# Graph edge counts in a GNN kernel: five groups in one pass of twenty fixed slots and one engine loop

## The chip, the cores and the metric

The kernel runs on one core of one Trainium2 chip. The metric is the device time of one execution in microseconds (us). The engines are named as in the profile: PE is TensorE, PEld its weight loads, DVE VectorE, ACT ScalarE, POOL GpSimd, SP SyncE, which here only issues DMAs. A name with a q at its end (DVEq) is the sequencer of that engine.

## The reference

The input is x (1250 nodes, 1024 features) and 40000 edges (src, dst), sorted by dst. One graph convolution is followed by one block of mixture-of-experts attention with a feed-forward network. The change concerns the graph convolution alone:

```python
edge_index = jnp.stack([src, dst])
x = x + _L0_gnn_ref(_layernorm(x, axis=-1), edge_index, L0_gnn_W, L0_gnn_b)
...
ei = jnp.concatenate([edge_index, jnp.stack([self_idx, self_idx], axis=0)], axis=1)
row, col = (ei[0], ei[1])
h = jnp.einsum('nd,od->no', x, W) + b
deg = jnp.zeros((num_nodes,), dtype=h.dtype).at[row].add(1.0)
deg_inv_sqrt = deg ** (-0.5)
norm = deg_inv_sqrt[row] * deg_inv_sqrt[col]
msg = norm[:, None] * h[col]
out = jax.ops.segment_sum(msg, row, num_segments=num_nodes)
```

## The kernel before

**The counts.** The edges become a dense 1250 by 1250 matrix of counts, so that the sum over the edges is a matrix product. The 1250 nodes are 10 tiles of 125 (`NT`, `T`), and the destinations of a tile are five groups of 25 (`VB`, `WD`); there are 50 groups, called windows in the code. The edges lie in 320 chunks of 125 (`NCH`), one edge per partition. For one chunk, DVE writes a one-hot row of 256 for the low byte of src (line 883, from `edges`) and a one-hot row of 128 for the key, made of dst and of the high part of src (line 885, from `keys`). PE multiplies the two and adds the product to the group's sums in PSUM (line 1541, `count`). One such pair and its matmul is called a slot here. As dst is sorted, a group touches a short run of chunks. Where the run begins and how long it is depends on the data. A short preparation on DVE and PE (lines 834 to 872) works it out and writes it to `plan`; both engines read it into registers with `value_load` (line 559, `plan_of`).

Each group has 4 fixed slots (`SLOTS`) and then an engine loop (`Fori`) of `rounds` times 4 slots. In the data of this case `rounds` is 1 for all 50 groups, so that there are 8 slots for each group, 40 for each tile and 400 in all. The fixed slots use buffers 0 to 3, those of the loop buffers 4 to 7. Each buffer has a semaphore `hot_used`: DVE waits on it before it writes the buffer again, and PE raises it with each count.

**What runs beside the counts.** The program of every engine is one queue in written order. While PE counts tile b it also turns that tile's normalised rows (`turn_tile`, line 1532, 8 transposes) and multiplies the tile before it with the weights of the graph layer (`transform(b - 1)`, lines 1551 and 1557: two bias matmuls and 48 matmuls in four parts of 12). The parts stand behind the counts of groups 0, 1, 2 and 3:

```python
parts = {0: range(0, 2), 1: range(2, 4), 2: range(4, 6), 3: range(6, KD)}
```

DVE makes the low half of the turned tile (`low_of_turned`, line 877), the reciprocal for the normalising (`scale_of_tile`, line 906), adds the self edges to the counts of the tile before (`add_self`, line 896, which waits for them to come back from DRAM) and makes their low half (`a_low`, line 901, which waits for `a_high`). ACT copies each group's sums out of PSUM (`take_window`, line 1253), makes the high half of the turned tile (line 1219), the statistics of the next tile (`tile_statistics`, lines 1238 to 1244), the high half of the counts (`a_high`, line 1258) and the copy of the transform's result out of its two banks (`keep_raw`, line 1227, which waits for `h_ready`, the end of `transform`). POOL splits the weights in 8 steps while the first tile is counted (lines 677 to 683), and normalises one tile's rows (line 726). SP stores the counts of a tile in DRAM when they are all out of PSUM, waits for that and loads them back in another shape (`sums_in`).

After the tenth tile PE runs `transform(NT - 1)`, waits for the last `a_low` and multiplies the counts with ones (line 1598, the degrees). From there on nothing is touched by the change.

Of the kernel before, what the change touches and what calls it, by code (L numbers as in the profile page):

```python
# [5 lines left out]
ALU = mybir.AluOpType  # L6
ACT = mybir.ActivationFunctionType
# [30 lines left out]
RING = (0, 1, 2, 5)  # L38
# [33 lines left out]
C_UPPER = C_LOW + 1  # L72
C_ID10 = C_UPPER + NW
# [32 lines left out]
def build(nc, x, src, dst, dst_rows, wg, bg, wsel, wqkv, wo, w1, b1, w2, rowvecs, ctab, gtab, rtab, out):  # L106
    ctx = ExitStack()

    def sb(name, shape, dt, where=None):
        return (where or ctx).enter_context(nc.sbuf_tensor(name, shape, dt))  # L110
# [4 lines left out]
    with ctx:  # L115
# [58 lines left out]
        plan = sb("plan", [1, 3 * NW], I32, gnn)  # L174
# [14 lines left out]
        hot_src = [h_hi[:, 1 + s // 4, s % 4 * SRC_LOW:(s % 4 + 1) * SRC_LOW] for s in range(2 * SLOTS)]  # L189
        hot_key = [h_hi[:, 3, s * PITCH:(s + 1) * PITCH] for s in range(2 * SLOTS)]  # L190
# [99 lines left out]
        hot_used = [sem(f"hot_used{s}") for s in range(2 * SLOTS)]  # L290
# [243 lines left out]
        def window_sums(w):  # L534

            return ps[:, RING[w % len(RING)], 0:SRC_LOW]

# [19 lines left out]
        def plan_of(engine, w):  # L557

            return [engine.value_load(plan[0:1, row * NW + w:row * NW + w + 1], min_val=least, max_val=most)  # L559
                    for row, least, most in ((0, 0, NCH - 1), (1, 1, NCH // SLOTS), (2, 0, NW * (NCH // SLOTS)))]  # L560

        @block.sync
        def _(sp):
            sp.dma_start(gconst[:, :], gtab).then_inc(const_in, 16)
            sp.dma_start(consts[:, :], ctab).then_inc(const_in, 16)
            sp.dma_start(b1c[:, :], b1).then_inc(b1_in, 16)
            sp.dma_start(rows_i[:, :, :], dst_rows).then_inc(edges_in, 16)
            sp.dma_start(edges_i[:, 0, :], src).then_inc(edges_in, 16)
            sp.dma_start(edges_i[:, 1, :], dst).then_inc(edges_in, 16)

# [4 lines left out]
            for b in range(NT):  # L575
# [4 lines left out]
                sp.wait_ge(window_out, VB * (b + 1))  # L580
# [243 lines left out]
        def _(dve):  # L824
# [13 lines left out]

            high = keys[:, 0, 0:NCH].bitcast(I32)
# [9 lines left out]
            dve.wait_ge(spans_spread, 1)  # L849
            least = ps[0:NW, 6, 0:NCH]  # L850
# [21 lines left out]
            dve.tensor_copy(plan[:, :], ps[0:1, 5, 0:3 * NW]).then_inc(plan_ready, 1)  # L872
# [35 lines left out]
            for s in range(SLOTS):  # L908
                dve.sem_inc(hot_used[SLOTS + s], ONE)
            dve.wait_ge(plan_ready, 1)  # L910
            block_keys(0)
            scale_of_tile(0)
            following = plan_of(dve, 0)
            for w in range(NW):
                b, v = w // VB, w % VB
                first, rounds, before = following
                for s in range(SLOTS):
                    if w:
                        dve.wait_ge(hot_used[s], w)
                    one_hot(s, first + s, v, b % 2)  # L920
                if w + 1 < NW:
                    following = plan_of(dve, w + 1)
                with dve.Fori(0, rounds) as i:
                    for s in range(SLOTS):
                        column = nc.s_assert_within(
                            first + SLOTS * (i + 1) + s, 0, ECOLS - 1,
                            skip_runtime_bounds_check_because="rounds ends at most 7 chunks after the last")
                        dve.wait_ge(hot_used[SLOTS + s], before + i + ONE)
                        one_hot(SLOTS + s, column, v, b % 2)
                if v == 0 and b + 1 < NT:  # L930
                    block_keys(b + 1)
                if v == 2:
                    low_of_turned(b, 0, 6)
                if v == 3 and b + 1 < NT:
                    scale_of_tile(b + 1)
                if v == 3 and b >= 1:
                    add_self(b - 1)
                if v == 4 and b >= 1:
                    a_low(b - 1)
# [269 lines left out]
        def _(act):  # L1209
# [37 lines left out]
            def take_window(w):  # L1247

                act.wait_ge(window_counted, w + 1)
                if w // VB >= 2:  # L1250

                    act.wait_ge(a_out, 32 * (w // VB - 1))
                act.activation(sums_out[:, w // VB % 2, w % VB, :], window_sums(w)[0:T], ACT.Copy).then_inc(window_out, 1)
# [9 lines left out]
            for w in range(NW):  # L1263
                b, v = w // VB, w % VB
                take_window(w)
                if v == 1:
                    high_of_turned(b, 0, 6)
                if v == 2 and b + 1 < NT:
                    tile_statistics(b + 1)
                if v == 3 and b >= 1:  # L1270
                    a_high(b - 1)
                if v == 4 and b >= 1:
                    keep_raw(b - 1)
# [231 lines left out]
        def _(pe):  # L1505
# [7 lines left out]
            for a in range(2):  # L1513
                for j in range(CPR):
# [7 lines left out]
            pe.matmul(ps[0:1, 5, NW:2 * NW], walk[:, 6:7], gconst[0:NW, C_ID10:C_ID10 + NW], start=True, stop=True)  # L1522
            pe.matmul(ps[0:1, 5, 2 * NW:3 * NW], walk[:, 6:7], gconst[0:NW, C_UPPER:C_UPPER + NW],
                      start=True, stop=True).then_inc(walk_turned, 1)
# [15 lines left out]
            def count(s, w, start):  # L1540
                pe.matmul(window_sums(w), hot_key[s], hot_src[s], start=start, stop=False, skip_group_check=True)\
                    .then_inc(hot_used[s], 1)
# [20 lines left out]
            parts = {0: range(0, 2), 1: range(2, 4), 2: range(4, 6), 3: range(6, KD)}  # L1563
            pe.wait_ge(zeros_ready, 1)
            following = plan_of(pe, 0)
            for w in range(NW):
                b, v = w // VB, w % VB
                rounds, before = following[1:]
                if w >= len(RING):

                    pe.wait_ge(window_out, w - len(RING) + 1)
                for s in range(SLOTS):
                    pe.wait_ge(hot_ready, SLOTS * before + SLOTS * w + s + 1)
                    count(s, w, s == 0)
                if w + 1 < NW:
                    following = plan_of(pe, w + 1)
                with pe.Fori(0, rounds) as i:
                    for s in range(SLOTS):
                        pe.wait_ge(hot_ready, SLOTS * before + SLOTS * i + SLOTS * (w + 1) + s + 1)
                        count(SLOTS + s, w, False)  # L1580

                pe.matmul(window_sums(w)[:, 0:1], no_keys, iota16[:, 0:1], start=False, stop=True, skip_group_check=True)\
                    .then_inc(window_counted, 1)
                if v == 0:
                    turn_tile(b, 0, xb[:, b % 2, :], 6)
                if v == 0 and b == 1:
                    pe.wait_ge(wg_split, 1)
                    pe.wait_ge(bias_rows_ready, 1)
                if v in parts and b >= 1:
                    transform(b - 1, parts[v])  # L1590
# [347 lines left out]
```

## Time and profile before

| what | value |
|---|---|
| median of 3 executions | 3139.75 us (3137.66 to 3141.16) |
| profiled execution, its own time | 3141.18 us |
| span of the profiled execution | 3139.4 us |
| mean granted clock of TensorE | 0.982 of full speed |
| PE, DVE, ACT, POOL busy | 92%, 62%, 42%, 15% of the span |

The span runs from the first to the last instruction; the time of the execution has 1.78 us more around it. The busy shares are means over stages of different kinds: the counts, which the change is about, take from 34 to 320 us, a tenth of the span, and the other nine tenths are attention and the feed-forward network.

### The profile page before, as it was taken

The page shows a single profiled execution, that of the slowest core. Times are in us where ns is not written, and L with a number is a line of the kernel's source. Part 1 is how long each engine was busy: PE and PEld are TensorE (multiplying, and loading weights), DVE is VectorE, ACT ScalarE, POOL GpSimd, SP SyncE. Part 2 cuts the span into 40 slices and gives each one's busy share as a digit, 9 for nine tenths or more (in the row PEclk, how much of TensorE's full clock was granted, in tenths as well). Part 3 has the DMA queues.
Part 4 walks back from the last instruction along what each step waited for, and adds up shares of the span by engine and source line. Part 5 has one row for each costly group of instructions (what it writes and reads, how often), then busy time and mean ns, then how long its engine had stood idle before and what let it go on. Part 6 is the DMA issues. An engine that isn't in the chain of part 4 may idle for free.

```text
span 3139.4 us, 54815 instructions
## 1 busy us (share of the span) xinstructions
PE 2882.3 (92%) x20307; PEld 1637.7 (52%) x20307; DVE 1947.5 (62%) x4489; ACT 1307.8 (42%) x2611; POOL 470.8 (15%) x336
## 2 busy tenths in 40 slices
PE   2777886999999999999999999999999999999988
PEld 1444444555555565656565655555555555555544
DVE  7666576565656566565656565656565656565775
ACT  1222443353534444444435353535262626262453
POOL 6000103111111111111101010102020202020330
PEclk9988998999999999999999999999999999999999
DMA  3221225220202121212111111111121212020344
GB/s 106 66 70 57 59 74 122 51 76 22 73 25 70 29 66 33 62 36 59 44 51 48 47 53 43 52 43 52 43 63 32 68 28 71 24 75 20 89 97 118
DMA packets 94393, 181.76 MB, mean 58 GB/s; under 512 B 8451, under 2 KB 56119, under 8 KB 94013
## 3 DMA queue, kind: packets, MB, share of 16 engines
q1 hardware_dynamic: 46170, 120.90, 12.8%
q10 hardware_dynamic: 43794, 41.93, 5.7%
q0 software_dynamic: 4176, 15.49, 2.4%
q8 instruction: 168, 2.75, 0.4%
q14 instruction: 85, 0.69, 0.1%
HBM read 161.00 MB, written 22.40 MB: 58 GB/s over the span
## 4 chain that ended last, share of the span: by engine, by line
PE 70%; DVE 13%; ACT 8%; issue 5%; DVEq 2%; ACTq 1%; DMA 1%; POOL 0%; SPq 0%; POOLq 0%
PE ps L1686 24%; PE ps L1718 21%; PE ps L1703 7%; PE ps L1781 3%; ACT pT L1400 3%; ACT p L1398 2%; PE ps L1766 2%; PE ps L1858 2%; PE ps L1747 2%; DVE v L1072 2%; PE ps L1767 2%; PE ps L1557 1%; DVEq L559 1%; PE ps L1836 1%; DVE h_hi L883 1%
## 5 line engine op out<-in xcount | busy, mean ns | idle before, releaser
L1686 PE MATMUL ps<-wo_hi,og_hi 128*128 128x512 f16 x1312 | 497.7, 379 | 3.0 <-DVE arena L1106 1.5
L1686 PE MATMUL ps<-wo_hi,og_lo 128*128 128x512 f16 x1312 | 497.1, 379 | 0.0
L1686 PE MATMUL ps<-wo_lo,og_hi 128*128 128x512 f16 x1312 | 497.1, 379 | 0.0
L1718 PE MATMUL ps<-wqkv_hi,xT_hi 128*128 128x512 f16 x1280 | 485.8, 379 | 0.0
L1718 PE MATMUL ps<-wqkv_lo,xT_hi 128*128 128x512 f16 x1280 | 485.6, 379 | 0.0
L1718 PE MATMUL ps<-wqkv_hi,xT_lo 128*128 128x512 f16 x1280 | 485.5, 379 | 0.0
L1100 DVE TENSOR_TENSOR pT<-p,pT 125x500 f16<-125x500 f32 x400 | 278.7, 697 | 223.6 <-ACT pT L1400 223.6
L1070 DVE TENSOR_TENSOR vprod<-ps,gv 125x512 f32<-125x512 f32 x160 | 110.3, 690 | 415.1 <-PE ps L1718 415.1
L753 POOL TENSOR_TENSOR wo_lo<-stage,wo_hi 128x1024 f16<-128x1024 f32 x64 | 136.4, 2130 | 1536.2 <-ACT stage L1433 1536.2
L1398 ACT ACTIVATE p<-ps,consts 125x500 f32<-125x500 f32 x400 | 269.7, 674 | 231.7 <-PE ps L1767 176.7
L1382 ACT ACTIVATE vt<-v 125x64 f16<-125x64 f32 x160 | 41.1, 257 | 716.7 <-DVE v L1072 716.7
L1106 DVE SCALAR_TENSOR_TENSOR arena<-ps,arena 125x512 f32<-125x512 f32 x320 | 220.3, 688 | 176.0 <-PE ps L1686 174.6
L1400 ACT ACTIVATE pT<-ps,consts 125x500 f16<-125x500 f32 x400 | 271.8, 679 | 0.0
L746 POOL TENSOR_TENSOR wqkv_lo<-stage,wqkv_hi 128x640 f16<-128x640 f32 x120 | 171.8, 1432 | 550.7 <-ACT stage L1421 550.7
L1703 PE MATMUL ps<-wqkv_hi,xT_hi 128*128 128x128 f16 x1280 | 224.1, 220 | 3.5 <-POOL tok L777 3.5
L1703 PE MATMUL ps<-wqkv_hi,xT_lo 128*128 128x128 f16 x1280 | 222.9, 220 | 0.0
L1703 PE MATMUL ps<-wqkv_lo,xT_hi 128*128 128x128 f16 x1280 | 222.9, 220 | 0.0
L1686 PEld LDWEIGHTS ps<-wo_hi,og_lo 128*128 128x128 f16 x1312 | 127.9, 97 | 155.5 <-issue 0.3
L1766 PE MATMUL ps<-qkT 128*128 128x250 f16 x800 | 189.6, 271 | 19.6 <-ACT pT L1400 19.6
L1718 PEld LDWEIGHTS ps<-wqkv_hi,xT_lo 128*128 128x128 f16 x1280 | 125.3, 98 | 151.5 <-issue 0.6
L1718 PEld LDWEIGHTS ps<-wqkv_hi,xT_hi 128*128 128x128 f16 x1280 | 125.2, 98 | 137.5 <-issue 0.6
L1686 PEld LDWEIGHTS ps<-wo_hi,og_hi 128*128 128x128 f16 x1312 | 127.9, 97 | 132.0 <-issue 4.3
(272 smaller groups left out, 5204.0 us busy)
## 6 DMA issues: line engine op xcount, KB each, us to landing
stage<-wqkv SPq DMA_DIRECT2D x128, 320.0 KB, 3.0
go_b<-goT_dram ACTq DMA_DIRECT2D x160, 250.0 KB, 4.5
stage<-wo SPq DMA_DIRECT2D x64, 512.0 KB, 3.9
xb<-x SPq DMA_DIRECT2D x20, 448.0 KB
a_dram<-h_hi SPq DMA_DIRECT2D x10, 560.0 KB
h_lo<-a_dram SPq DMA_DIRECT2D x10, 560.0 KB
x_dram<-xb SPq DMA_DIRECT2D x10, 500.0 KB
x_dram<-rowvecs POOLq DMA_DIRECT2D x10, 500.0 KB, 21.7
```

The lines of the kernel that those rows point to most:

```text
L746: pool.tensor_tensor(wqkv_lo[:, c, :], stage[:, c % 2, 0:WQKV], wqkv_hi[:, c, :], ALU.subtract)\
L753: pool.tensor_tensor(wo_lo[:, c - KD, :], stage[:, c % 2, :], wo_hi[:, c - KD, :], ALU.subtract)\
L1070: chain.step(dve.tensor_tensor(vprod[:, :, :], ps[0:T, values_bank(i), :].rearrange("p (e c) -> p e c", e=EX), gate.to_broadcast([T, EX, P ...
L1100: dve.tensor_tensor(pT_lo[:, j % 2, 2 * u:2 * u + 2, :, 0:T], p_block(j, u), pT_hi[:, j % 2, 2 * u:2 * u + 2, :, 0:T], ALU.subtract).then_ ...
L1106: dve.scalar_tensor_tensor(into, ps[0:T, 6 + n % 2, :], 1.0 / (SQ * SW), into, ALU.mult, ALU.add)\
L1398: act.activation(p32[:, n % 2, :], scores, ACT.Exp, bias=consts[0:T, C_LNP:C_LNP + 1], scale=1.0 / (SQ * SQ * P ** 0.5))
L1400: act.activation(pT_hi[:, j % 2, 2 * u:2 * u + 2, :, 0:T], scores.rearrange("p (t s c) -> p t s c", t=2, s=CH), ACT.Exp, bias=consts[0:T, ...
L1686: last = pe.matmul(ps[:, 6 + half, :], o_part_[:, j % 2, k, a, :], w_part[:, k, half * HALF:(half + 1) * HALF], start=(k == 0 and o_part_ ...
L1703: last = pe.matmul(ps[:, 2 + i % 2, 0:2 * P], x_part[:, k, i, :], w_part[:, k, 0:2 * P], start=(k == 0 and x_part is xT_hi and w_part is w ...
L1718: last = pe.matmul(ps[:, values_bank(i), :], x_part[:, k, i, :], w_part[:, k, 2 * P:WQKV], start=(k == 0 and x_part is xT_hi and w_part is ...
L1766: pe.matmul(into, qkT[:, 1, 2 * u + a, :], qkT[:, 0, CH * j:CH * (j + 1), 0:T], start=True, stop=False)
L1781: last = pe.matmul(ps[:, AV, base + first:base + 2 * P + 1], part[:, j % 2, t, a, :], vt[:, t, first:2 * P + 1], start=(t == 0 and part is ...
```

## The change

Five groups of a tile now share one pass. Each tile has 20 fixed slots, group after group, and then one engine loop, whose body has 20 slots too. The number of its rounds is the greatest of the five groups; in this data it is 1, so that a tile has 40 slots as before. The slots go round a ring of 10 buffers, and slot n waits until PE has used slot n - 10. `plan` now has a row of first chunks for the 50 groups and two rows for the 10 tiles, and the preparation has ten more small DVE instructions for it (`tour`). Two groups share a PSUM bank, so that ACT takes the sums out in three copies for a tile (`take_sums`), all of them after the tile's loop. The DMAs of the edges are issued ahead of the large constant table `gtab`, and DVE begins with the rows of dst as soon as these are there.

```diff
+PASS = VB * SLOTS
+RING = 10
+SUM_BANKS = (VB + 1) // 2
...
+        def window_sums(v):
+
+            return ps[:, v // 2, v % 2 * SRC_LOW:(v % 2 + 1) * SRC_LOW]
...
+        def rounds_of(engine, b):
+
+            return [engine.value_load(plan[0:1, at + b:at + b + 1], min_val=least, max_val=most)
+                    for at, least, most in ((NW, 1, NCH // SLOTS), (NW + NT, 0, NT * (NCH // SLOTS)))]
+
+        def firsts_of(engine, b):
+
+            return [engine.value_load(plan[0:1, VB * b + v:VB * b + v + 1], min_val=0, max_val=NCH - 1) for v in range(VB)]
...
-            sp.dma_start(gconst[:, :], gtab).then_inc(const_in, 16)
+            sp.dma_start(rows_i[:, :, :], dst_rows).then_inc(rows_in, 16)
             sp.dma_start(consts[:, :], ctab).then_inc(const_in, 16)
-            sp.dma_start(b1c[:, :], b1).then_inc(b1_in, 16)
-            sp.dma_start(rows_i[:, :, :], dst_rows).then_inc(edges_in, 16)
             sp.dma_start(edges_i[:, 0, :], src).then_inc(edges_in, 16)
             sp.dma_start(edges_i[:, 1, :], dst).then_inc(edges_in, 16)
+            sp.dma_start(gconst[:, :], gtab).then_inc(const_in, 16)
+            sp.dma_start(b1c[:, :], b1).then_inc(b1_in, 16)
...
-            dve.wait_ge(const_in, 32)
-            dve.wait_ge(edges_in, 48)
-
-            dve.tensor_copy(ident16[:, :], ident)
-            dve.tensor_copy(iota16, gconst[0:T, C_KEY:C_KEY + VB * PITCH + SRC_LOW])
+            dve.wait_ge(rows_in, 16)
...
+            for b in range(NT):
+                rounds, before = following
+                for v in range(VB):
+                    for s in range(SLOTS):
+                        number = SLOTS * v + s
+                        slot, again = number % RING, number // RING
+                        if b:
+                            dve.wait_ge(hot_used[slot], PASS // RING * before + PASS // RING * b + again)
+                        elif again:
+                            dve.wait_ge(hot_used[slot], again)
+                        one_hot(slot, firsts[v] + s, v, b % 2)
+                    if v == 0:
+                        scale_of_tile(b)
+                    if v == 3:
+                        low_of_turned(b, 0, 6)
+                if b >= 1:
+                    add_self(b - 1)
                 with dve.Fori(0, rounds) as i:
...
+                if b + 1 < NT:
                     block_keys(b + 1)
+                    following = rounds_of(dve, b + 1)
+                    firsts = firsts_of(dve, b + 1)
+                if b >= 1:
                     a_low(b - 1)
...
+            for b in range(NT):
+                if b + 1 < NT:
                     tile_statistics(b + 1)
+                high_of_turned(b, 0, 6)
+                if b >= 1:
+                    keep_raw(b - 1)
                     a_high(b - 1)
+                for part in range(SUM_BANKS):
+                    take_sums(b, part)
...
-            parts = {0: range(0, 2), 1: range(2, 4), 2: range(4, 6), 3: range(6, KD)}
+            parts = {1: range(0, 2), 2: range(2, 4), 3: range(4, 6), 5: range(6, KD)}
...
+                for v in range(VB):
+                    last = pe.matmul(window_sums(v)[:, 0:1], no_keys, iota16[:, 0:1], start=False, stop=True,
+                                     skip_group_check=True)
+                    if v % 2 or v == VB - 1:
+                        last.then_inc(window_counted, 1)
+                if b >= 1:
+                    transform(b - 1, parts[VB])
```

The order of instructions on three engines shows what this moves. ACT in tile 2, before: L1253 is `take_window`, L1219 the high half of the turned tile, L1238 to L1244 the statistics, L1258 `a_high`, L1227 `keep_raw`.

```order
L1253 ACTIVATE h_hi<-ps 125x256 [waits a_out,window_counted] x2
L1219 ACTIVATE xT_hi<-ps 128x8x125 [waits turned]
L1253 ACTIVATE h_hi<-ps 125x256 [waits a_out,window_counted]
L1238 ACTIVATE h_hi,mean<-xb 125x1024 [waits xn_ready,x_in1]
L1241 ACTIVATE h_hi,square<-xb,mean 125x1024 [waits x_mean]
L1244 ACTIVATE std<-square,consts 125x1 [waits x_square]
L1253 ACTIVATE h_hi<-ps 125x256 [waits a_out,window_counted]
L1258 ACTIVATE aT_hi<-h_lo 125x10x125 [waits a_self]
L1253 ACTIVATE h_hi<-ps 125x256 [waits a_out,window_counted]
L1227 ACTIVATE xT_hi<-ps 125x8x64 [waits h_ready]
L1227 ACTIVATE xT_lo<-ps 125x8x64
```

The same tile on ACT with the change: L1258 is now `keep_raw`, L1291 `a_high` and L1285 `take_sums`.

```order
L1269 ACTIVATE h_hi,mean<-xb 125x1024 [waits xn_ready,x_in1]
L1272 ACTIVATE h_hi,square<-xb,mean 125x1024 [waits x_mean]
L1275 ACTIVATE std<-square,consts 125x1 [waits x_square]
L1250 ACTIVATE xT_hi<-ps 128x8x125 [waits turned]
L1258 ACTIVATE xT_hi<-ps 125x8x64 [waits h_ready]
L1258 ACTIVATE xT_lo<-ps 125x8x64
L1291 ACTIVATE aT_hi<-h_lo 125x10x125 [waits a_self]
L1285 ACTIVATE h_hi<-ps 125x512 [waits a_out,window_counted]
L1285 ACTIVATE h_hi<-ps 125x512 [waits window_counted]
L1285 ACTIVATE h_hi<-ps 125x256 [waits window_counted]
```

`keep_raw` stood behind the copies of the tile and behind `a_high`; it now stands ahead of both.

PE at the end of a tile's group 3 before, with the loop's end (L1577), the matmul that closes the group (L1582) and the fourth part of `transform` (L1557), and what follows:

```order
L1577 REGISTER_ALU
L1577 COMPARE_AND_BRANCH
L1582 MATMUL ps<-h_hi,h_lo 128x1
L1557 MATMUL ps<-arena,xT_hi 128x512 x4
L1557 MATMUL ps<-arena,xT_lo 128x512 x2
L1557 MATMUL ps<-arena,xT_hi 128x512 x4
L1557 MATMUL ps<-arena,xT_lo 128x512 x2
L1573 ISA [waits window_out]
L1541 MATMUL ps<-h_hi 128x256 [waits hot_ready]
```

PE at the end of a tile with the change; L1616 is the loop, L1623 closes the groups, L1588 is `transform` and L1605 the first fixed slot of the next tile:

```order
L1616 REGISTER_ALU
L1616 COMPARE_AND_BRANCH
L1623 MATMUL ps<-h_hi,h_lo 128x1 x5
L1588 MATMUL ps<-arena,xT_hi 128x512 x4
L1588 MATMUL ps<-arena,xT_lo 128x512 x2
L1588 MATMUL ps<-arena,xT_hi 128x512 x4
L1588 MATMUL ps<-arena,xT_lo 128x512 x2
L1605 ISA [waits window_out]
L1572 MATMUL ps<-h_hi,h_lo 128x256 [waits hot_ready]
```

The last part of the transform, which had the fixed slots and the loop of group 4 behind it, is now the last thing that PE does in a tile.

DVE around `a_low` at the end of a tile, before (L901 is `a_low`, L883 and L885 the next tile's first slot):

```order
L923 REGISTER_ALU
L923 COMPARE_AND_BRANCH
L901 TENSOR_TENSOR aT_lo<-h_lo,aT_hi 125x10x125 [waits a_hi_ready]
L883 ISA [waits hot_used0]
L883 TENSOR_SCALAR h_hi<-h_hi,edges 125x256
L885 REGISTER_ALU
L885 TENSOR_SCALAR h_hi<-h_hi,keys 125x128
```

DVE at the same place with the change; L567 is `firsts_of`, L927 `a_low`, L909 the next tile's first slot:

```order
L567 TENSOR_LOAD plan
L567 ISA x2
L567 TENSOR_LOAD plan
L567 ISA x2
L567 TENSOR_LOAD plan
L567 ISA x2
L567 TENSOR_LOAD plan
L567 ISA x2
L927 TENSOR_TENSOR aT_lo<-h_lo,aT_hi 125x10x125 [waits a_hi_ready]
L945 ISA
L909 ISA [waits hot_used0]
L909 TENSOR_SCALAR h_hi<-h_hi,edges 125x256
```

The reads of `plan` for a whole tile stand together now, and `a_low` still stands ahead of the next tile's first slot.

## Rows read from the trace of the kernel before

**Rows 1.** The page: the whole execution.

```profile
span 3139.4 us, 54815 instructions
```

**Rows 2.** Groups of instructions, 34 to 320 us: count, busy and mean, idle before them.

```profile
L883 DVE TENSOR_SCALAR h_hi<-h_hi,edges 125x256 f16<-125x256 f16 x400 | 134.8, 337 | 79.0 <-issue 51.5 <-PE ps L1541 25.9
L1541 PE MATMUL ps<-h_hi 125*128 125x256 f16 x400 | 79.1, 302 | 85.6 <-DVE h_hi L885 76.4 <-issue 5.6
```

**Rows 3.** Line 559, the reads of `plan`: ns min/median/max.

```profile
L559 DVEq TENSOR_LOAD <-plan x150: 296/303/1241, 31.7 to 312.6; - x150
L559 DVEq FUSED_REGOPS  x150: 183/190/221, 32.3 to 312.9; - x150
```

**Rows 4.** Timeline, VectorE: start us, duration us, what, idle before.

```profile
75.06 0.28 DVE L883 TENSOR_SCALAR h_hi<-h_hi,edges 125x256 f16<-125x256 f16 x1
...
226.90 0.29 DVE L883 TENSOR_SCALAR h_hi<-h_hi,edges 125x256 f16<-125x256 f16 x1 [1.65 <-issue]
...
293.38 0.28 DVE L883 TENSOR_SCALAR h_hi<-h_hi,edges 125x256 f16<-125x256 f16 x1
...
293.74 0.28 DVE L883 TENSOR_SCALAR h_hi<-h_hi,edges 125x256 f16<-125x256 f16 x1
```

**Rows 5.** Timeline of tile 7, TensorE, and VectorE's restart.

```profile
217.38 1.91 PE L1532 MATMUL ps<-consts,xb 125*128 125x125 f32 x8
...
223.30 1.04 PE L1541 MATMUL ps<-h_hi 125*128 125x256 f16 x8
...
223.72 0.28 DVE L883 TENSOR_SCALAR h_hi<-h_hi,edges 125x256 f16<-125x256 f16 x1 [3.36 <-PE ps L1541]
...
224.21 1.02 PE L1557 MATMUL ps<-arena,xT_hi 128*128 128x512 f16 x4
...
226.79 0.60 PE L1541 MATMUL ps<-h_hi 125*128 125x256 f16 x4
```

**Rows 6.** The granted clock in windows: length, PE busy, PEclk, DMA share, GB/s.

```profile
242.00:243.00 1.00, 0.00 (x0) 0.50 0.18 60
...
247.00:248.00 1.00, 1.00 (x4) 0.50 0.61 131
```

**Rows 7.** Timeline: GpSimd's normalising and the VectorE instruction beside it.

```profile
233.36 1.35 POOL L726 TENSOR_SCALAR xb<-xb,mean,rstd 125x1024 f32<-125x1024 f32 x1 [25.84 <-DVE rstd L906]
...
233.72 1.07 DVE L883 TENSOR_SCALAR h_hi<-h_hi,edges 125x256 f16<-125x256 f16 x1
```

**Rows 8.** Timeline of the end of the counts, 319 to 332 us.

```profile
319.68 0.38 ACT L1253 ACTIVATE h_hi<-ps 125x256 f32<-125x256 f32 x1 [2.00 <-PE ps L1582]
319.96 0.59 ACT L1227 ACTIVATE xT_hi<-ps 125x512 f32<-125x512 f32 x1
...
320.44 0.60 ACT L1227 ACTIVATE xT_lo<-ps 125x512 f32<-125x512 f32 x1
...
328.74 0.29 DVE L896 TENSOR_TENSOR h_lo<-h_lo,consts 125x125 f32<-125x125 f32 x1 [9.19 <-DMA h_lo<-a_dram]
...
329.06 1.25 ACT L1258 ACTIVATE aT_hi<-h_lo 125x1250 f16<-125x1250 f32 x1 [8.02 <-DVE h_lo L896]
...
330.34 1.46 DVE L901 TENSOR_TENSOR aT_lo<-h_lo,aT_hi 125x1250 f16<-125x1250 f32 x1 [1.31 <-ACT aT_hi L1258]
...
331.86 0.10 PEld L1598 LDWEIGHTS ps<-ones,aT_hi 125*128 125x128 f16 x1 [0.22 <-DVE aT_lo L901]
```

**Rows 9.** Timeline and DMA table of the start of the kernel.

```profile
14.27 0.23 DVE L832 CAST ident<-consts 128x128 f16<-128x128 f32 x1 [14.27 <-DMA xn<-dst]
...
34.00 0.69 DVE L883 TENSOR_SCALAR h_hi<-h_hi,edges 125x256 f16<-125x256 f16 x1 [2.13 <-issue]
...
61.70 2.13 POOL L683 TENSOR_TENSOR arena<-arena 128x1024 f16<-128x1024 f32 x1
...
gconst<-gtab SPq DMA_DIRECT2D x1, 673.5 KB, 3.6
```

**Rows 10.** Windows of line 883 alone: length, DVE busy and count, PEclk, DMA.

```profile
34.00:63.80 29.80, 21.98 (x21) 1.00 0.32 100
```

More of the change, by code:

```diff
@@ L71 @@
 C_LOW = C_CHUNK + NCH
-C_UPPER = C_LOW + 1
-C_ID10 = C_UPPER + NW
+C_ID10 = C_LOW + 1
 CCOLS = C_ID10 + NCH // CPR
@@ L289, in build @@
         rstd_ready = sem("rstd_ready")
-        hot_used = [sem(f"hot_used{s}") for s in range(2 * SLOTS)]
+        hot_used = [sem(f"hot_used{s}") for s in range(RING)]
+        rows_in = sem("rows_in")
         keys_ready = sem("keys_ready")
@@ L906, in scale_of_tile @@
                 dve.reciprocal(rstd[:, t % 2:t % 2 + 1], std[:, t % 2:t % 2 + 1]).then_inc(rstd_ready, 1)
-            for s in range(SLOTS):
-                dve.sem_inc(hot_used[SLOTS + s], ONE)
             dve.wait_ge(plan_ready, 1)
             block_keys(0)
[L912 to L922, printed above, removed]
-                with dve.Fori(0, rounds) as i:
[L924 to L930, printed above, removed]
-                    block_keys(b + 1)
[L932 to L938, printed above, removed]
@@ new lines, in _ @@
+            following = rounds_of(dve, 0)
+            firsts = firsts_of(dve, 0)
+            for b in range(NT):
[15 more added lines that the diff above has]
+                    add_self(b - 1)
+                with dve.Fori(0, rounds) as i:
+                    for v in range(VB):
+                        for s in range(SLOTS):
+                            number = SLOTS * v + s
+                            slot, again = number % RING, number // RING
+                            column = nc.s_assert_within(
+                                firsts[v] + SLOTS * (i + 1) + s, 0, ECOLS - 1,
+                                skip_runtime_bounds_check_because="the plan keeps every first chunk that far from the end")
+                            dve.wait_ge(hot_used[slot], PASS // RING * before + PASS // RING * i + PASS // RING * (b + 1) + again)
+                            one_hot(slot, column, v, b % 2)
+                if b + 1 < NT:
+                    block_keys(b + 1)
+                    following = rounds_of(dve, b + 1)
+                    firsts = firsts_of(dve, b + 1)
+                if b >= 1:
@@ L1245, in tile_statistics, with take_sums @@
                                bias=consts[0:T, C_EPS:C_EPS + 1], scale=1.0 / D).then_inc(std_ready, 1)
[L1247 to L1253, printed above, removed]
+            def take_sums(b, part):
+                act.wait_ge(window_counted, SUM_BANKS * b + part + 1)
+                if b >= 2 and part == 0:
+                    act.wait_ge(a_out, 32 * (b - 1))
+                first, n = 2 * part, min(2, VB - 2 * part)
+                act.activation(sums_out[:, b % 2, first:first + n, :].rearrange("p v c -> p (v c)"),
+                               ps[0:T, part, 0:n * SRC_LOW], ACT.Copy).then_inc(window_out, 1)
             def a_high(b):
@@ L1538, in _, with count @@
             pe.wait_ge(plan_ready, 1)
-            def count(s, w, start):
-                pe.matmul(window_sums(w), hot_key[s], hot_src[s], start=start, stop=False, skip_group_check=True)\
-                    .then_inc(hot_used[s], 1)
+            def count(slot, v, start):
+                pe.matmul(window_sums(v), hot_key[slot], hot_src[slot], start=start, stop=False, skip_group_check=True)\
+                    .then_inc(hot_used[slot], 1)
             def transform(t, steps=range(KD)):
```

101 lines of the change are left out of this document (54 added, 47 removed).

## The prediction

> **What bounds the kernel now.** I read the page first: 3139.4 us, PE 92% busy [rows 1]. That share is a mean; the stage of the change has to be read by itself. The groups of instructions from 34 to 320 us show DVE writing the source one-hots of 400 slots, 134.8 us busy, with 79.0 us idle just before them, 51.5 of it "issue", where nothing that the profile shows was awaited; PE's counts were idle for 85.6 us before them, mostly because of DVE [rows 2]. So in this stage neither engine is full. The "issue" is the reading of `plan`: a read costs 0.30 us and its register work 0.19 [rows 3], three of them stand ahead of each loop, and the timeline shows the pause, 1.65 us [rows 4]. The rest is PE's: it turns a tile and multiplies behind group 0, and DVE, with four buffers for each half of the slots, cannot run ahead of it.
>
> The period of a tile is what eight tiles pay. Tile 1 starts at 75.06 and tile 9 at 293.38 [rows 4]: 218.3 / 8 = 27.29 us. The rest of the stage is the first tile, up to 75.06, and the end, from 293.38 to the first degree weight at 331.86 [rows 8], 38.48 us. These three are the terms of the sum. Behind 331.86 nothing changes.
>
> **The change, part by part.**
>
> *What it removes.* 40 of 50 loop entries and 80 of 150 reads of `plan` on DVE. If the pauses were all that bounded the stage, that would be most of 51.5 us. But five groups of fixed slots also stand in one row now, PE's parts of `transform` stand between them, and the last part stands behind the tile's loop. So I follow one tile (2 to 9) from DVE's first slot, time 0, and ask what lets the next tile begin.
>
> 1. Groups 0 and 1 are eight slots of 0.36 start to start [rows 4], 2.9 us, and about 0.1 for the reciprocal between them. POOL then normalises, and one DVE instruction beside it took 1.07 for 0.28 [rows 7], 0.8 more. The last two counts and the start of the transposes: 0.3. PE turns the tile at 4.1.
> 2. From the first transpose to the counts behind the first part took 217.38 to 223.30, 5.92 us [rows 5]. That was at the lower of TensorE's two levels: the granted clock is 0.50 of full, 1.2 GHz, from a pause of PE on until deep into this burst [rows 6]. PE pauses between tiles after the change too (step 6), so I keep it: 10.0.
> 3. Four counts take 0.44 (eight and a closing matmul 0.91, 223.30 to 224.21) and a part of 12 matmuls 2.58 (224.21 to 226.79) [rows 5]. Groups 2 and 3 with their parts: 6.04. PE comes to group 4 at 16.05.
> 4. DVE is held by the ring: slot 26 needs the buffer of slot 16, the first of group 4. It restarts 0.42 after that count starts (223.30, 223.72) [rows 5], at 16.5. 14 slots remain, 5.0 us: 21.5. `low_of_turned`, `add_self`, the loop's entry and slots 16 to 25 all lie in DVE's waits before, and cost nothing; they have about 4 us of cover, and would cost their own time without it. Last count and closing matmuls, 0.4: 21.9.
> 5. The last part of `transform`: 2.58 us and 0.2 to its end at the upper level, 24.7; at the lower level 512 columns take 0.427 us, twelve 5.1, so 27.2.
> 6. ACT waits for this (`h_ready`) in `keep_raw`, and behind it in its queue stand `a_high` and the three `take_sums`. `keep_raw` is twice 0.48, start to start, `a_high` 1.25, then on DVE `a_low` 1.46 [rows 8], less the overlap of DVE's next instruction: 3.7 in all. Behind `a_low` in DVE's queue stands slot 0 of the next tile.
>
> The period is then 28.4 us at the upper level in step 5, and 30.9 at the lower. Before, `keep_raw` and the end of `transform` had group 4 beside them, and `a_high` stood ahead; now they close a ring over PE, ACT and DVE. In step 4 PE is fed every 0.36 us and works perhaps a third of it for 5 us. No row shows such a long thin stretch. Before, the level had fallen by 242.0, after a thin stretch and a pause [rows 6]. That lies between the two ends, so I take the middle, 29.6. The seven reads of `plan`, 7 x 0.49 = 3.4 us [rows 3], stand ahead of `a_low`, which waits some 5 us anyway: nothing. On PE the reads stand behind queued matmuls: nothing.
>
> The Trainium skill speaks against this step as well: by "TensorE: Matmul & The Clock Gate", section "HAM oscillation — how this bites in real kernels", bursts of matmuls with waits between them start at the lower clock each time. By that rule step 5 would be at the lower level in every tile, and the sum +32 instead of +19.4.
>
> *First tile.* DVE's first instruction waited for dst until 14.27, and the first slot was at 34.00 [rows 9]. The table landed early, 3.6 us after its issue [rows 9]; behind the edges it lands later, but before 14.3, when all of this had landed. DVE's work on the edges now lies ahead of the table. Ten small instructions (about 2 us) and four more reads (2.0) are added. Bounds for the first slot: 34, no gain, and 25; I take 27, nearer to the second, because some 10 us of DVE's wait and its work on the edges go, less the 4 us added. That is worth little: until POOL's last split ends at 63.8 [rows 9], 21 slots took 29.8 us [rows 10], 1.42 each. Seven us are five slots, 26 by 63.8, and the other 14 take 5.0. But at the end of this tile no `a_low` covers the seven reads: 0.3 for the keys, 3.4 for the reads, 0.6 for the rest. Tile 1 starts at 73.1 instead of 75.06: -2.0 (bounds -0.4 and -2.6).
>
> *End.* In tile 9 `a_high` of tile 8 ends at the period less 1.4. Three copies take 1.4 us, store and load 8.7 (from 320.06, the end of the copy at 319.68, to 328.74), the last chain 3.1 (328.74 to 331.86) [rows 8]. So the degrees begin a period and 11.8 after tile 9's start: 41.4 instead of 38.48, +2.9 (+1.7 and +4.2). PE's own end, `transform` of tile 9, is 3.6 us ahead of that.
>
> *Sum.* -2.0 + 8 x (29.6 - 27.29) + 2.9 = +19.4 us (18.5 from the eight periods). Ends: about +8 and +32. The profiled execution took 3141.18 us, so 3160.6; the median of the runs shown is 1.4 us lower, so **3159**.
>
> **The rivals.** Less than 0.2% (6.3 us) can't be told from no change here.
>
> - *Forecast, slower by 8 to 32 us, 68%.* For it: every wait in steps 4 to 6 stands in the order of the instructions, and each duration in a row.
> - *PE never falls to the lower level, faster.* The place is step 2. The transposes, the bias and the first matmuls would take 2.1 us less: period 26.3, sum -2.0 - 7.9 - 0.4 = -10.3, 3129 us. It decides from a period of 27.4 down: there the eight periods and the end only just eat the gain of the first tile. Against it: DVE's slots can't start before `a_low`, so PE has had no work for nearly 4 us in each tile, and before the level fell in every pause of this kind, as by 242.0 [rows 6]. 11%.
> - *The ring does not close, faster by far.* Were `keep_raw` and `a_low` off the path, DVE's sum (40 x 0.36 and some 4 us) and PE's (5.9 + 7.7 + 4.4) would give about 19 us a tile, 8 x -8.3 = -66 us. For it: 79 us of DVE's idle time [rows 2]. Against it: the queue of ACT. 5%.
> - *Within 6 us, 16%.* A period of 26.8 to 28.1: PE rises sooner in the burst, because the thin counts of groups 0 and 1 precede it, or POOL's instruction costs DVE nothing.
> - *More than 20 slots in a loop.* Had one group in a tile needed two rounds, all five would run 20 slots more, 7.2 us. The 400 slots [rows 2] are 50 times 8, so no group does: 0%.
>
> **How the numbers follow.** The likeliest is the first, 3159. Its own range is 3148 to 3172. Eight times in ten asks for more on both sides: 3138 takes in nearly all of "within", and 3174 leaves some 5% above, if `a_in` comes so late that `add_self` holds DVE. Faster 16%, same 16%, slower 68%.
>
> **What would show it.** The steps are right if ACT's `keep_raw` (L1258) waits for PE's last part in each tile, if `a_low` (L927) is released by ACT and is DVE's longest wait, 4 to 6 us, and if the first slots of tiles 1 and 9 are 237 us apart. The first slot near 27 and the second tile near 73 show the first term. The granted clock at the last part shows which end of step 5 holds. I am wrong if DVE never waits for `a_low`, or if PE's last counts of a tile come well before 21 us into it.

## The result, and the profile after

The changed kernel takes 3172.48 us (median of 4 executions, 3171.38 to 3173.52), the kernel before 3138.74 (4 executions). The ratio is 1.0106, 95% interval 1.0089 to 1.0124: slower by 33.7 us. The profiled execution has a span of 3171.4 us, 32.0 more than before [rows 1], with a mean granted clock of 0.969 instead of 0.982.

First the groups of instructions from 27 to 350 us, the same two as in [rows 2]: line 909 is now DVE's one-hot of src, 1572 PE's count.

```profile
L909 DVE TENSOR_SCALAR h_hi<-h_hi,edges 125x256 f16<-125x256 f16 x400 | 117.8, 294 | 52.7 <-PE ps L1572 41.9 <-issue 10.7
L1572 PE MATMUL ps<-h_hi,h_lo 125*128 125x256 f16 x400 | 95.4, 308 | 89.1 <-DVE h_lo L911 80.0
```

The "issue" before DVE's slots did fall, from 51.5 to 10.7 us, and all its idle time there from 79.0 to 52.7. The change did what it says, and the kernel is slower. So the reader has to see where the time went that DVE got back, and that is in a group of its own, the low half of the counts. The waits from 60 to 360 us:

```profile
ACT xT_hi L1258 <- PE ps L1588: 177.3, 9, 20.1
DVE aT_lo L927 <- ACT aT_hi L1291: 60.3, 9, 7.1
```

`keep_raw` (line 1258) waits for PE in 9 tiles, and `a_low` (line 927) for ACT in 9 tiles, 60.3 us in all. The timeline shows the ring closing between tiles 4 and 5 (start us, duration us, instruction, idle before):

```profile
191.95 1.45 PE L1588 MATMUL ps<-arena,xT_hi 128*128 128x512 f16 x4
...
193.18 1.06 PE L1588 MATMUL ps<-arena,xT_lo 128*128 128x512 f16 x2
...
194.04 1.91 PE L1588 MATMUL ps<-arena,xT_hi 128*128 128x512 f16 x4
...
195.75 0.64 PE L1588 MATMUL ps<-arena,xT_lo 128*128 128x512 f16 x2
196.42 0.60 ACT L1258 ACTIVATE xT_hi<-ps 125x512 f32<-125x512 f32 x1 [20.13 <-PE ps L1588]
196.91 0.59 ACT L1258 ACTIVATE xT_lo<-ps 125x512 f32<-125x512 f32 x1
197.39 1.25 ACT L1291 ACTIVATE aT_hi<-h_lo 125x1250 f16<-125x1250 f32 x1
...
198.67 1.46 DVE L927 TENSOR_TENSOR aT_lo<-h_lo,aT_hi 125x1250 f16<-125x1250 f32 x1 [6.89 <-ACT aT_hi L1291]
...
200.05 0.28 DVE L909 TENSOR_SCALAR h_hi<-h_hi,edges 125x256 f16<-125x256 f16 x1
```

PE runs the last part of `transform` up to 196.4, ACT's `keep_raw` and `a_high` follow without a gap, then `a_low`, then the first slot of the next tile. The terms of the sum come from three first slots and the first degree weight:

```profile
77.59 0.28 DVE L909 TENSOR_SCALAR h_hi<-h_hi,edges 125x256 f16<-125x256 f16 x1 [5.50 <-issue]
...
229.04 0.28 DVE L909 TENSOR_SCALAR h_hi<-h_hi,edges 125x256 f16<-125x256 f16 x1
...
319.79 0.28 DVE L909 TENSOR_SCALAR h_hi<-h_hi,edges 125x256 f16<-125x256 f16 x1
...
361.71 0.10 PEld L1636 LDWEIGHTS ps<-ones,aT_hi 125*128 125x128 f16 x1 [3.30 <-DVE aT_lo L927]
```

| term | before | after | difference | predicted |
|---|---|---|---|---|
| start to tile 1 | 75.06 | 77.59 | +2.5 | -2.0 |
| eight periods | 218.3 (27.29 each) | 242.2 (30.28 each) | +23.9 | +18.5 |
| tile 9 to the degrees | 38.48 | 41.92 | +3.4 | +2.9 |
| behind the degrees | | | +2.1 | 0 |
| span | 3139.4 | 3171.4 | +32.0 | +19.4 |

The fourth line is 32.0 less the other three.

### The profile page after: what moved, and what is told of

The parts are those of the page before. It is cut to its first block, busy times and chain, and to the rows that moved or that the text cites. A ratio compares the mean times of both kernels' runs of the same rounds, so it can differ in the third digit from the quotient of the medians.

```text
span 3171.4 us, 53872 instructions
## 1 busy us (share of the span) xinstructions
PE 2918.2 (92%) x20305; PEld 1642.4 (52%) x20305; DVE 1945.5 (61%) x4498; ACT 1301.9 (41%) x2591; POOL 471.0 (15%) x336
## 4 chain that ended last, share of the span: by engine, by line
PE 72%; DVE 12%; ACT 8%; issue 5%; ACTq 1%; DMA 1%; DVEq 1%; POOL 0%; SPq 0%; POOLq 0%
PE ps L1724 24%; PE ps L1756 21%; PE ps L1741 7%; PE ps L1588 4%; PE ps L1819 3%; ACT pT L1431 3%; ACT p L1429 2%; PE ps L1804 2%; PE ps L1896 2%; PE ps L1785 2%; DVE v L1103 2%; PE ps L1805 2%; PE ps L1874 1%; DVE h_lo L911 1%; DVE mx L1124 1%
```

## The experiments

All times are medians, with a ratio to the kernel before as run beside them. "The changed kernel" is 3172.48, ratio 1.0106.

**Sums first.** ACT's order in a tile is the only edit.

```diff
                 high_of_turned(b, 0, 6)
                 if b >= 1:
-                    keep_raw(b - 1)
                     a_high(b - 1)
                 for part in range(SUM_BANKS):
                     take_sums(b, part)
+                if b >= 1:
+                    keep_raw(b - 1)
```

> The changed kernel, but ACT's work of a tile in another order: a_high, the three take_sums, and keep_raw last (was keep_raw, a_high, take_sums). Theory (the ring): DVE's next tile waits for a_low, a_low for a_high, and a_high stands in ACT's queue behind keep_raw, which waits for PE's last part of transform. With keep_raw last this wait is gone; a_low should not wait at all, and DVE starts the next tile when its seven register reads and a_low are done: slots end 22.1 us into a tile, keys 0.3, reads 3.4, a_low 1.4, so a period of 27.2 us instead of 30.3, and 9 x 3.1 = 28 us less than the changed kernel, about 3145 us. Rival (PE and its clock): the tile is long because PE works at the lower level, not because of the ring; then a_low's wait moves to another releaser, the period stays above 29 and the time within 8 us of the changed kernel.

Measured: 3149.92 us, ratio 1.0035 (1.0023 to 1.0048), 22.6 us less than the changed kernel. The waits from 60 to 362 us:

```profile
DVE aT_lo L927 <- issue: 44.1, 8, 5.7
ACT xT_hi L1258 <- PE ps L1589: 24.4, 9, 3.0
```

`a_low` no longer waits for ACT, so the ring was real and its edge is the order of ACT's queue. The period is 28.5 us, from first slots at 76.85 and 304.91, and not 27.2. What stands ahead of `a_low` is now "issue", 5.3 to 5.7 us a tile, where I had 3.4 for the seven reads. The rows of line 567, five of the seven reads, in the changed kernel, and one of them in this kernel between 243 and 245 us:

```profile
L567 DVEq TENSOR_LOAD <-plan x50: 297/302/1224, 31.5 to 315.3; - x50
```

```profile
L567 DVEq TENSOR_LOAD <-plan x1: 1264/1264/1264, 243.6 to 243.6; - x1
```

The reads start 0.60 us apart (242.4, 243.0, 243.6), not 0.49, and one of the five took 1.2 instead of 0.30: 7 x 0.60 + 0.9 = 5.1. That is so in each of the nine tiles here; in the changed kernel, whose reads stand at the same place, only the first tile has such a read. Why was not tried. So opening the ring also uncovers the reads and makes one of them dearer.

**The last part ahead of the loop.**

```diff
-            parts = {1: range(0, 2), 2: range(2, 4), 3: range(4, 6), 5: range(6, KD)}
+            parts = {1: range(0, 2), 2: range(2, 4), 3: range(4, 6), 4: range(6, KD)}
...
-                if b >= 1:
-                    transform(b - 1, parts[VB])
```

> The changed kernel, but the last part of transform stands behind the fixed slots of group 4, ahead of the tile's loop (was: behind the loop). Theory (the ring): h_ready comes some 5 us earlier, a_low is ready before DVE asks for it, but the part now delays the first counts of the loop, for which DVE's slots 30 to 39 wait: PE at group 4 by 16.6, part to 19.7 at the upper level (22.2 at the lower), ten slots 3.6, then keys, reads and a_low 5.1: a period of 28.8 at the upper level, 31.3 at the lower. As the part follows on a full burst I take the upper one: 28.8, 12 us less than the changed kernel. Rival (the place of the part does not matter, the length is PE's sum at its level): same time within 5 us, a_low still waits for ACT over 3 us.

Measured: 3168.32 us, ratio 1.0091 (1.0074 to 1.0108), 4 us less. The waits from 60 to 362 us:

```profile
DVE aT_lo L927 <- issue: 44.1, 8, 5.7
DVE h_hi L909 <- PE ps L1572: 54.8, 36, 1.9
```

The ring is open here too: `a_low` waits for nothing but the reads. But nearly nothing is gained: the rival had the time right, though not its wait. The first slots of tiles 1 and 9 are at 76.41 and 321.95, a period of 30.7. The level of the last part is not the reason. The window of the part (length, PE busy, PEclk) and what DVE does behind the slots, in the tile that starts at 199.07:

```profile
216.00:220.00 4.00, 4.00 (x26) 1.00 0.00 0
...
222.64 0.33 DVE L916 TENSOR_SCALAR keys<-edges 125x328 f32<-125x328 f32 x1
228.66 1.46 DVE L927 TENSOR_TENSOR aT_lo<-h_lo,aT_hi 125x1250 f16<-125x1250 f32 x1 [5.69 <-issue]
```

The part runs from 216.04 to 218.63, 2.6 us at a granted clock of 1.00, and ends 19.6 us into the tile (19.7 expected); the slots end at 23.6 (23.3). But keys, reads and `a_low` took 7.4 us, from 222.64 to the next tile at 230.04, where I had 5.1: the reads were mis-sized here as in "Sums first". DVE's slots wait for PE for 54.8 us (41.9 in the changed kernel), as the part now stands ahead of the last of them, and PE has nothing to do until the next tile's first slot. The granted clock from 108 to 258 us is 0.78, no more than in the changed kernel:

```profile
108.00:258.00 150.00, 110.64 (x515) 0.78 0.19 57
```

A wait taken away at one place was paid in the loop and in the reads, which nothing covers now.

**Reads ahead of the loop.**

```diff
+                if b + 1 < NT:
+                    following = rounds_of(dve, b + 1)
+                    following_firsts = firsts_of(dve, b + 1)
                 if b >= 1:
                     add_self(b - 1)
                 with dve.Fori(0, rounds) as i:
...
-                    following = rounds_of(dve, b + 1)
-                    firsts = firsts_of(dve, b + 1)
```

> The changed kernel, but DVE reads the next tile's seven values of the plan ahead of the loop, where it waits for PE, instead of behind it. Theory (the ring): in tiles 1 to 9 the reads were under a_low's wait, which grows by their 3.4 us, and nothing is gained there; only tile 0, which has no a_low, starts the next tile 3 to 5 us sooner. In all 3 to 5 us less than the changed kernel. Rival (the reads are what DVE loses): 9 x 3.4 = 31 us less.

Measured: 3171.57 us, ratio 1.0101 (1.0084 to 1.0118), which can't be told from the changed kernel. The rival's 31 us are excluded: the reads cost nothing while the ring is closed. Tile 1 began 6.3 us sooner (71.30 for 77.59), more than expected, and tile 2 4.9 us (103.21 for 108.06), and that was lost again, as the seven tiles behind it took 30.96 us each for 30.25. The waits from 60 to 362 us say how:

```profile
DVE h_lo L922 <- issue: 27.6, 7, 4.0
DVE aT_lo L927 <- ACT aT_hi L1292: 60.8, 10, 7.7
```

Up to 4.0 us of reads now stand ahead of the loop, where the waits for PE that follow hide only some 3 us (1.25 and 1.51 in the changed kernel's tile from 200 us on). The loop ends later, and PE's last part with it.

**The old front.** The table is loaded first again, and DVE starts when table and edges are there; `tour` and the seven reads stay.

```diff
-            sp.dma_start(rows_i[:, :, :], dst_rows).then_inc(rows_in, 16)
+            sp.dma_start(gconst[:, :], gtab).then_inc(const_in, 16)
             sp.dma_start(consts[:, :], ctab).then_inc(const_in, 16)
...
+            dve.wait_ge(const_in, 32)
             dve.wait_ge(rows_in, 16)
+            dve.wait_ge(edges_in, 32)
```

> The changed kernel, but the large table is loaded first again and DVE waits for table and edges before its first instruction, as in the kernel before; the new plan, its ten small instructions and the seven reads stay. Theory (the front gave nothing because the table came later and DVE shared the time with POOL's splits): the first slot comes 3 to 6 us later than in the changed kernel, but POOL's splits end at the same time, so that tile 1 starts 1 to 3 us later and the time is 1 to 3 us more. Rival (the later table made it slower): first slot earlier than 35, time 1 to 3 us less.

Measured: 3175.38 us, ratio 1.0116 (1.0099 to 1.0132), 2.9 more than the changed kernel, at the edge of what can be told. The front of the changed kernel first, then that of this one:

```profile
15.82 0.15 DVE L858 TENSOR_SCALAR walk<-gconst 50x1 f32<-50x1 f32 x1 [4.79 <-PE ps L1546]
...
23.32 3.09 DVE L884 TENSOR_TENSOR tour<-tour 1x10 f32<-1x10 f32 x4
...
26.92 1.35 DVE L897 CAST ident<-consts 128x128 f16<-128x128 f32 x1
...
35.10 2.20 DVE L909 TENSOR_SCALAR h_hi<-h_hi,edges 125x256 f16<-125x256 f16 x1 [5.21 <-issue]
```

```profile
42.18 0.29 DVE L911 TENSOR_SCALAR h_hi<-h_hi,edges 125x256 f16<-125x256 f16 x1 [5.21 <-issue]
...
77.86 0.29 DVE L911 TENSOR_SCALAR h_hi<-h_hi,edges 125x256 f16<-125x256 f16 x1 [5.38 <-issue]
```

Loading the edges first does move the first slot by 7.1 us. But the additions had moved it by 8.2 the other way (42.18 against 34.00 in [rows 9]), of which I had 4. And 7.1 us at the first slot are 0.3 us at tile 1 (77.86 against 77.59). Most of the rest lies in the eight periods, which are 2.0 us longer together (first slots at 77.86 and 322.06). In the changed kernel `a_low` waited 5.20 and 6.68 us in two of these tiles and 6.9 in the others; here it waits 6.7 to 6.9 in all eight. Whether the front brings that about was not tried.

**Both together: sums first, reads ahead.** The two edits shown above under these names.

> The order of ACT of e1_sums_first and DVE's reads of e3_reads_ahead together. With the ring open, e1's DVE stood for 5.3 to 5.7 us at the seven reads ahead of a_low, in a period of 28.5. Theory (once the ring is open, DVE's queue is the bound, and each us taken from it counts): ahead of the loop the reads lie beside the waits for PE that follow (about 1.3 and 1.5 us are left there), so some 3 of 5.5 us are saved, and as PE pauses less, its turn may come at the upper level: a period of 24 to 26, 23 to 40 us less than e1 (3150), 3110 to 3127 us. Rival (PE bounds e1 as well, by its level): the waits just move to PE's counts, period 28, time within 5 us of e1.

Measured: 3100.39 us, ratio 0.9875 (0.9859 to 0.9892). That is 49.5 us less than sums first alone, more than was expected, and 39.5 less than the kernel before. First slots stand at 97.32 and 257.52, tiles 2 and 9: a period of 22.9. TensorE's waits from 90 to 260 us, and its windows:

```profile
PE ps L1574 <- DVE h_lo L911: 1.0, 4, 0.3
...
97.32:257.52 160.20, 151.83 (x722) 0.88 0.27 76
```

PE waits 1.0 us for DVE in seven tiles and is busy 151.8 of 160.2 us. The bound has moved to PE. In sums first alone DVE waited 20.4 us for PE from 97 to 257 us and stood 33.0 us ahead of `a_low`; here it stands 20.9 us at the reads ahead of `add_self`, 3.0 a tile, and its slots never wait for PE. Neither edit is worth this by itself: the reads alone gave nothing, sums first alone 22.6.

**`a_low` a tile later.** As the last, with this edit:

```diff
+                if b >= 2:
+                    a_low(b - 2)
                 if b + 1 < NT:
                     following = rounds_of(dve, b + 1)
...
-                if b >= 1:
-                    a_low(b - 1)
+            a_low(NT - 2)
             add_self(NT - 1)
```

> As e5_sums_first_reads_ahead, and DVE makes a_low one tile later, behind its fixed slots and ahead of the reads, so that nothing stands between the last slot of a tile and the first of the next but the keys. Theory (DVE's queue is the bound): a_low's 1.4 us is added to a place where DVE's wait is already filled by the reads, so that the period is the same within 0.5 us, time within 5 us of e5. Rival (what stands between two tiles counts, since it delays POOL's normalising and PE's turn): 1.4 us a tile less, 12 us less than e5.

Measured: 3099.64 us, ratio 0.9875 (0.9858 to 0.9891). No change. The time is as the theory had it, but not for its reason: PE bounds the tile in both kernels, with 151.8 and here 152.8 us busy of the same 160.2.

**Fillers.** The changed kernel with more work for PE in the loop:

```diff
                             count(number % RING, v, False)
+                            pe.matmul(ps[:, 5, 0:256], iota16[:, 0:128], iota16[:, 0:256], start=True, stop=True)
```

> The changed kernel with one more matmul of 256 columns, of constants into an unused bank, behind each count in the tile's loop (20 a tile): it adds work of no use, to keep PE from the thin stretch. Theory (the level of TensorE's clock falls in the thin stretch of the loop, and the last part of transform then takes 5 us instead of 2.6): the granted clock stays up to the last part, the part takes 2.6 us in each tile, a_low's wait falls from 6.9 to 5.2 or less, the period from 30.3 to 28 or 29 and the time by 10 to 20 us, though PE does more. Rival (the level is set by the pause between the tiles alone): the level in the last part stays low, fillers cost 0.2 us each where PE is not waiting, and the time is the same or up to 10 us more.

Measured: 3150.38 us, ratio 1.0034 (1.0021 to 1.0047). It does 200 matmuls of no use more, and is 22.1 us faster than the changed kernel. The granted clock from 108 to 258 us and `a_low` of one tile:

```profile
108.00:258.00 150.00, 124.10 (x653) 0.86 0.24 71
...
160.63 1.46 DVE L927 TENSOR_TENSOR aT_lo<-h_lo,aT_hi 125x1250 f16<-125x1250 f32 x1 [5.21 <-ACT aT_hi L1291]
```

In the changed kernel the granted clock of the same 150 us was 0.80. In windows of 1 us from 110 to 260, 61 were below 0.75 there and 40 here (36 in the kernel before). `a_low` waits 5.2 us, where it waited 6.9 in most tiles. The period is 28.1, from first slots at 77.37 and 302.28. The nine waits of `a_low` in the tiles fall from 60.3 to 47.2 us: 13.1 of the 22.1 us go with the last part at its upper level. What the other 9 are was not separated.

**Reads in two places.** As both together, with three of the reads behind `low_of_turned` and four ahead of the loop:

```diff
                     if v == 3:
                         low_of_turned(b, 0, 6)
+                        if b + 1 < NT:
+                            following = rounds_of(dve, b + 1)
+                            following_firsts = [first_of(dve, b + 1, 0)]
                 if b + 1 < NT:
-                    following = rounds_of(dve, b + 1)
-                    following_firsts = firsts_of(dve, b + 1)
+                    following_firsts += [first_of(dve, b + 1, u) for u in range(1, VB)]
```

> As e5_sums_first_reads_ahead, but the seven reads stand in two places where DVE waits for PE: three behind low_of_turned (2.1 us of wait behind it) and four ahead of the loop (1.3 and 1.5 us of wait behind them). Theory (reads cost nothing where a wait covers them, 0.76 us each where it does not): one or two us a tile less than e5, 8 to 18 us less in all. Rival (PE bounds the tile by then): same time as e5 within 4 us.

Measured: 3097.95 us, ratio 0.9869 (0.9853 to 0.9886), 2.4 us less. The rival is right: PE bounds the tile.

**Reads in two places, with fillers; and with the old front.** Two kernels: the last one with the added line of "Fillers", and the last one with the edit of "The old front".

> e8_spread_reads with the fillers of e7_fillers: one more matmul of 256 columns, of constants into an unused bank, behind each count in the tile's loop. In e5 and e8 PE no longer waits for DVE between two tiles, and yet its granted clock is 0.5 for some 7 us in each tile, from the first part of the turn on. Theory (the thin stretch in the loop lowers the level even without a pause): with fillers the level stays up, some 3 us a tile, 25 us less than e8 (3098), about 3073. Rival (fillers only cost): PE bounds the tile now, 20 fillers of 0.11 to 0.2 us cost up to 2 us a tile where no wait covers them, so 0 to 18 us more than e8.

Measured: 3088.23 us, ratio 0.9832 (0.9819 to 0.9846), the fastest of all. The gain is 9.7 us, not 25. The expectation had the lower level for some 7 us in each tile of the kernel without fillers; it was there in 33 of 150 windows of 1 us from 110 to 260, some 5 us a tile. The windows of this kernel:

```profile
108.00:258.00 150.00, 142.41 (x871) 1.00 0.27 78
```

The level stays up throughout, and the period falls from 22.7 to 21.2 (first slots at 95.68 and 243.99). The fillers hand back part of what the level gives: PE's counts wait for DVE for 14.1 us from 60 to 320, 6.7 without them. What bounds the 21.2 was not tried.

> e8_spread_reads with the loads and DVE's first work in the old order, as in e4_old_front, where the first slot came 7.1 us later (42.18 for 35.10) but tile 1 only 0.3 us. Theory (the first tile is bound by what comes behind the first slot, DVE sharing the time with POOL's splits until 62 us): the same here, 0 to 4 us more than e8. Rival (the seven us at the front are gained in full once the ring is open): 7 us more than e8.

Measured: 3099.46 us, ratio 0.9872 (0.9857 to 0.9887), 1.5 us more. The new front is worth next to nothing even with the ring open.

## Why the prediction was right, and where it was off

The direction and the mechanism held: `keep_raw` waits for PE in each tile, and `a_low` for ACT, which is DVE's longest wait in a tile. Two of the signs missed in size: that wait is 6.9 us in most tiles and not 4 to 6, and tiles 1 and 9 are 242.2 us apart and not 237. The number was 13.5 us too low, 12.6 of it in the terms of the table above. It lies 1.5 us under the upper end of the range and 0.5 above the forecast's own 3148 to 3172, and that it stayed inside is partly luck: 6.6 us of the miss come from the first tile, outside its bounds, and from behind the degrees, and the range had been widened for neither.

*Steps 1 to 4* hold to 0.7 us. (The rows headed "tile 7" in [rows 5], from which steps 2 and 3 are made, are of tile 6, from 211.88 to 238.92; nothing hangs on the number.) In the tile that starts at 200.05 the turn starts at 4.05 (predicted 4.1), the counts behind the first part at 10.58 (10.0), the counts of group 4 at 16.64 (16.05) and the closing matmuls at 22.4 (21.5 to 21.9). *Step 6* holds: from the end of the part at 225.4 to the next tile at 229.04 are 3.6 us (3.7).

*Step 5* is the term that was mis-sized. The working had 28.4 us for the upper level and 30.9 for the lower, and the sum took the middle. The eight periods are 30.5, 30.6, 30.7, 30.7, 29.0, 29.7, 30.4 and 30.7: six at the lower level, one at the upper, one between. Windows of the changed kernel show the last part ahead of tile 5, the start of tile 5, and the last part at its end, the only one at the upper level throughout (length, PE busy, PEclk):

```profile
192.00:196.00 4.00, 4.00 (x15) 0.57 0.01 4
...
200.00:208.00 8.00, 6.66 (x22) 0.50 0.61 197
222.00:226.00 4.00, 3.30 (x19) 1.00 0.02 4
```

The level is down in the last part at 192, recovers, and is down again from 199 to 209, so that most tiles pay twice, where a tile before paid once. The periods gave +23.9. The middle had +18.5, 5.4 too low, and the lower value in all eight would have had +28.9, 5.0 too high, as a period at the lower level is 30.4 to 30.7 and not 30.9. So in the sum neither was nearer; but the middle is the period of one tile in eight (29.7), and no row spoke for it. The fillers show that the level is a cost of its own, 22 us in this kernel.

The Trainium skill's "HAM oscillation — how this bites in real kernels" in "TensorE: Matmul & The Clock Gate" has each burst of matmuls behind a wait start at the lower clock. The trace agrees at the start of a tile (PE had waited 4.17 us at 200.55, and the clock is 0.50 from 200 to 208) and, for the last part, in six tiles of eight, though what stands ahead of that part is no long wait but a count every 0.36 us. The prediction gave this case as +32; its own terms give -2.0 + 28.9 + 4.2 = +31.1. That the span came out at +32.0 is chance in good part: the periods would have been 5.0 too high, and the first tile and the stretch behind the degrees, which the rule doesn't touch, 6.6 too low.

*The first tile* was wrong in sign, +2.5 for -2.0, even outside its bounds. The first slot came at 35.10, not near 27. The four additions of `tour` took 3.09 us where ten instructions were to take 2, table and PE held DVE until 15.82, and `ident16` and the first keys, 1.35 and 1.05 us, stood behind `plan`. From there the slots ended 3.0 us late. Then the seven reads, which no `a_low` covers in this tile, and the loop's exit took 5.50 us, where I had 4.0 (3.4 and 0.6 for the rest), and this 1.5 is the other part of the miss of 4.5. The reads were priced by the two durations in [rows 3], 0.49, and not by their distance of 0.60, though the longest of that row, 1.24, was there to see; behind `a_low`'s wait this cost nothing, at the end of the first tile 1.5 us, and ahead of the first slot 1.1, as the four more reads took 3.1 there (5.21 for the 2.13 of [rows 9]) and not 2.0.

*The end* was sized well, +3.4 for +2.9. *Behind the degrees* nothing was said to change, and 2.1 us came. The first 8 us of the low half of the aggregation ran at other levels, first in the kernel before, then after:

```profile
354.60:362.60 8.00, 8.00 (x30) 0.79 0.00 0
```

```profile
384.40:392.40 8.00, 7.97 (x24) 0.63 0.00 0
```

0.16 of 8 us are 1.3 us. No instruction was changed there. Why the level came back later was not tried.

Of the rivals, "PE never falls to the lower level" gave 3129 us and did not happen. "The ring does not close" gave a period of 19 and -66 us; opened by hand, with the reads out of the way, it was 22.9 and -39.5. So its mechanism was sound, and its number too good: part of the gap is the lower level, without which, in the kernel with fillers, the period is 21.2, and the other 2 us were not tried.

## What to carry to other kernels

When work of several steps is gathered into one pass, write down for each engine what stood between two steps and has no cover now, and follow the queue from the last result of a pass to the first instruction of the next: here one line of ACT's order was worth 22.6 us. A wait has to be removed together with what it hides: reads alone gave nothing, ACT's order alone 22.6 us, both together 72. Where a level of the clock decides between two periods, say which tiles will be at which level and why: here the middle was the period of one tile in eight, and missed the sum as far as the lower end did.

## What the runs showed of the hardware

- More work made the kernel faster. 200 matmuls of 256 columns without use, in a loop where PE was fed every 0.36 us, took the granted clock up, from 0.80 to 0.86 in the changed kernel and from 0.89 to 1.00 in the opened one (from some 110 to 260 us), and 22.1 and 9.7 us off the time.
- A `value_load` on DVE takes 0.60 us from one to the next, of which the load is 0.30. In the kernel with the sums first one load of each tile took 1.2; in the changed kernel one in nine tiles did, with the reads at the same place.
- DVE instructions beside POOL's split of the weights took 2.07 and 2.14 us instead of 0.24 to 0.27 (at 40.58 and 47.06 us in the changed kernel), and one beside its normalising and a split 2.50 (at 43.28), so that slots gained before the splits are mostly lost in them: 7.1 us at the first slot were 0.3 at tile 1.
